# Two weight folds of a four-layer attention and feed-forward kernel moved into the feed-forwards ahead of them

## Chip, cores and metric

One of the eight cores of a Trainium2 chip runs the whole program; everything is one launch. The metric is the device time of one execution in microseconds (us), lower is better. Engines are named as the profile names them: PE is TensorE, DVE is VectorE, ACT is ScalarE, POOL is GpSimd, SP is SyncE, which here issues most DMAs.

## What is computed

The input `x` has 16 rows of 128 tokens with 256 features, the context `ctx` 16 rows of 128 with 64 features. Four layers follow each other, each of an attention and a feed-forward, always on the layer-normed `x` and added to it:

```python
x = x + _L0_xattn_ref(_layernorm(x), ctx, ctx, Wc, bc)
x = x + _L0_ffn_ref(_layernorm(x), ...)        # 8 experts, a top 2 for every output
x = x + _L1_xattn_ref(_layernorm(x), ctx, Wq, w_kc_q, w_kc_kv, W_qr, W_kr, Wo)
x = x + _L1_ffn_ref(_layernorm(x), ...)        # gate and up of 704, rounded to fp8 steps
x = x + _L2_xattn_ref(_layernorm(x), ctx, Wq, w_kc_q, w_kc_kv, W_qr, W_kr, Wo)
x = x + _L2_ffn_ref(...);  x = x + _L3_xattn_ref(...);  x = x + _L3_ffn_ref(...)
```

The change is about the second and the third attention (L1 and L2). Both have 16 heads and a chain of small weight products in front of the scores and behind the values:

```python
q_big = einsum('bshk,hkq->bshq', (hidden_q @ Wq.T).reshape(b, s, H, K), w_kc_q)   # H 16, K 128, q 192
q_r, k_r = einsum('bshq,hqr->bhsr', q_big, W_qr), einsum('bld,hdr->bhlr', kv_rope, W_kr)
attn = softmax(einsum('bhsr,bhlr->bhsl', q_r, k_r))
out  = einsum('bhsd,hkd->bshk', attn @ kv_rope, w_kc_kv).reshape(b, s, H * K) @ Wo.T
```

In L2 `q_big` is turned by position (rope) before `W_qr`. None of the weight products depends on `x`, so the kernel multiplies them together once per launch. That is what is called a fold here.

## The kernel before

A tile is one row of 128 tokens; each phase runs over the 16 tiles. The phases are functions inside `build`, called in turn: `layer0_attn` (A0), `layer0_ffn` (F0), `latent_attn` (A1, the second attention), `layer1_ffn` (F1, the second feed-forward), `rotary_attn` (A2, the third attention), `layer2_ffn`, `layer3_attn`, `layer3_ffn`. Each phase consists of one or more `nc.Block()`s. In a block every engine has its own list of instructions, in the order in which the code issues them, with semaphore waits written out by hand; an engine never passes a waiting instruction. At the end of a block all engines wait for each other. SBUF beyond the fixed tensors is one `arena`, whose parts are placed by hand with `Arena(at).take(n)`; PSUM is `ps`, eight banks of 512 fp32 columns. Every fp32 product runs as two PE instructions, so the profile counts twice what the code says.

**The fold of A1** (lines 1122 to 1171) is a block of its own between F0 and the tiles of A1. SP issues seven loads (7.2 MB). PE makes 32 products of `qr` with `kr` (L1141, contraction 64, 96 columns of weights, 64 moving), which ACT copies to `dm` (L1165); 16 products of `kv` with `wo` (L1147) that become `bf` (L1167); 32 products of `kq` with `dm` (L1153), copied to `mh` (L1169); and 32 products of `wq` with `mh` (L1159), copied to `af` (L1171). `latent_tiles` then begins with the layer norm of tile 0 and the queries from `af` (L1280).

**The fold of A2** (L1363 to L1417) is the same in kind. The loads are 7.7 MB. PE makes for each head and each half `f` a product with 64 columns of weights (L1385, to `da`) and, right behind it, one with 32 (L1386, to `db`); then 16 of `kv` with `wo` (L1391, to `bf`); then 32 of `wq` with `kq` (L1401), two heads at a time, which ACT copies into `af` in two pieces (L1416, L1417). The block of A2's tiles begins with the statistics of tile 0 on DVE (L544), its normalised rows, and the queries (L1548).

**The end of F0.** In step p, PE computes the router logits of tile p (L851, L852) and the expert outputs of tile p - 2 (L859), four quarters each. `shares(j)` (L867) transposes the expert weights, which ACT sums up in `chosen(j)` (L917, eight instructions), after DVE has found the two largest logits. In the last step, p = 17, only tile 15's work is left: `outputs(15, 0)`, `shares(15)`, `outputs(15, 1)`, `biases(15)` (L871), `outputs(15, 2)` and `outputs(15, 3)`. ACT scales every quarter (`scaled`, L908), POOL adds the experts up (L825, L827, L829) and DVE adds the sum to `X` (L947).

**A tile of F1.** PE's order in step i is `rows_turn(i + 1)` (L1810, two transposes), `gate_up(i + 1)` (L1820, eight products), `hidden_turn(i - 1)` (L1829, six transposes), `down(i - 1)` (L1838, six products). ACT's order in step i is `rows_in(i + 1)` (L1883, the copy of the transposed rows), `gate(i)` (L1887, the silu), `scaled(i + 2)` (L1867), `grown(i)` (L1893), `hidden(i - 1)` (L1899 and L1900, the copies of the transposed hidden tile, for which `down` waits). DVE's order is `gate_up(i)` (L1725, L1729), the rows of tile i + 2 (L1706 to L1712), `product(i)` (L1734 to L1740, which waits for `gate(i)`), the rounding of the rows, `result(i - 2)` (L1754, L1756), the rounding of the hidden tile (L1662, L1665), and the statistics of tile i + 4 (L544). PE reads and writes PSUM banks 0 to 5 and 7 in F1; bank 6 is free.

## Time and profile before

| | us |
|---|---|
| median of three timed runs | 2102.13 |
| lowest and highest of them | 2090.48, 2104.6 |
| the profiled execution, its own time | 2093.78 |
| its span, first to last instruction | 2092.0 |
| F0's last instruction on DVE ends, A1's first query product starts | 500.65, 558.77 |
| F1's last instruction on DVE ends, A2's first instruction on DVE starts | 958.04, 1007.83 |

All times of the profile count from the start of the span. A row of a timeline gives the start, the time for which the engine was busy with the group, the engine, the line, what is written and read, the shapes and the number of instructions; in brackets stands how long the engine had been idle and what released it. "PEclk" is the granted clock of TensorE as a share of 2.4 GHz: 1.00 is 2.4 GHz and 0.50 is 1.2 GHz.

### The profile page before, as it was taken

What the parts mean: (1) busy time and instruction counts of PE and PEld (TensorE: products, weight loads), DVE (VectorE), ACT (ScalarE), POOL (GpSimd) and SP (SyncE); (2) the same over time, 40 slices, a digit from 0 to 9 for tenths busy, and PEclk for the clock granted to TensorE, in tenths of its full rate; (3) what the DMA queues carried; (4) which work ended last, traced back from release to release, by engine and by line L of the source; (5) the groups of instructions that cost most, each with busy time, mean ns of one, the idle gap of its engine ahead of it and who ended that gap; (6) DMA issues with size and microseconds to landing.
All of it is one profiled execution on the core that took longest, in us unless ns stands there. A gap on an engine that the chain in (4) does not pass through costs nothing. (4 is left out here: it accounts for less than half of the span.)

```text
span 2092.0 us, 32803 instructions
## 1 busy us (share of the span) xinstructions
PE 1789.1 (86%) x11917; PEld 1197.1 (57%) x11917; DVE 1206.1 (58%) x2483; ACT 840.9 (40%) x3221; POOL 829.2 (40%) x808
## 2 busy tenths in 40 slices
PE   5997999995799995556999999997899889995695
PEld 4663333333777773223888888885454456664572
DVE  5776999993166657992344444444552335555434
ACT  4773544542256653331444444443101046561340
POOL 4662456652064444551444554441000023331445
PEclk8999999996699996555999999996999979995797
DMA  5000000004110000004000000001000000004354
GB/s 227 2 1 1 0 1 0 1 0 113 43 31 2 1 1 1 0 0 151 2 2 2 2 2 2 2 2 62 0 0 1 12 14 1 1 1 175 94 134 131
DMA packets 20339, 63.69 MB, mean 30 GB/s; under 512 B 4148, under 2 KB 12540, under 8 KB 17844
## 3 DMA queue, kind: packets, MB, share of 16 engines
q1 hardware_dynamic: 15812, 49.66, 6.7%
q0 software_dynamic: 4368, 11.93, 2.3%
q8 instruction: 97, 1.59, 0.3%
q14 instruction: 62, 0.51, 0.1%
HBM read 51.21 MB, written 10.35 MB: 29 GB/s over the span
## 5 line engine op out<-in xcount | busy, mean ns | idle before, releaser
L573 ACT ACTIVATE prb<-ps,nmx 128x128 f32<-128x128 f32 x1024 | 361.9, 383 | 127.5 <-DVE nmx L532 127.2
L567 POOL TENSOR_TENSOR prb<-prb,rden 128x512 f32<-128x512 f32 x256 | 265.4, 1042 | 332.7 <-DVE rden L537 332.6
L573 ACT ACTIVATION_READ_ACCUMULATOR prb<-ps,nmx 128x1 f32 x1024 | 227.1, 222 | 0.0
L1442 POOL TENSOR_TENSOR arena<-arena 128x256 f32<-128x256 f32 x192 | 135.3, 730 | 182.1 <-DVE arena L1466 182.1
L541 DVE COPY prT<-ps 128x512 f32<-128x512 f32 x192 | 130.4, 679 | 114.8 <-PE ps L587 113.4
L532 DVE TENSOR_REDUCE nmx<-ps 128x4 f32<-128x512 f32 x256 | 169.7, 679 | 5.2 <-PE ps L1181 3.9
L562 POOL TENSOR_TENSOR RS<-VR,mhalf 128x1 f32<-128x1 f32 x96 | 81.5, 849 | 182.5 <-DVE VR L548 182.4
L587 PE MATMUL ps<-C,prb 128*128 128x128 f32 x768 | 124.0, 285 | 23.7 <-POOL prb L567 13.1
L851 PE MATMUL ps<-arena 128*128 128x512 f32 x256 | 128.7, 626 | 9.1 <-ACT arena L892 9.1
L859 PE MATMUL ps<-arena 128*128 128x512 f32 x256 | 128.5, 628 | 0.0
L2188 PE MATMUL ps<-arena 128*128 128x512 f32 x256 | 121.3, 619 | 4.7 <-DVE arena L2325 4.3
L1192 PE MATMUL ps<-arena,cT 128*128 128x256 f32 x512 | 124.0, 386 | 0.0
L1465 DVE TENSOR_TENSOR arena<-ps,arena 128x512 f32<-128x512 f32 x96 | 66.0, 687 | 95.0 <-PE ps L1548 73.1
L587 PEld LDWEIGHTS ps<-C,prb 128*128 128x128 f32 x768 | 87.2, 144 | 55.3 <-POOL prb L567 35.6
L1192 PEld LDWEIGHTS ps<-arena,cT 128*128 128x128 f32 x512 | 92.3, 190 | 26.4 <-issue 16.4
L544 DVE BATCH_NORM_STATS2 ST<-X 128x6 f32<-128x256 f32 x96 | 40.1, 418 | 111.2 <-PEq L1122 55.0
L1548 PE MATMUL ps<-xnT,arena 128*128 128x128 f32 x768 | 93.2, 276 | 0.5 <-ACT xnT L1494 0.5
L1548 PE MATMUL ps<-arena 128*128 128x128 f32 x768 | 93.2, 276 | 0.0
L1548 PEld LDWEIGHTS ps<-xnT,arena 128*128 128x128 f32 x768 | 89.3, 192 | 2.4 <-ACT xnT L1494 0.7
L1548 PEld LDWEIGHTS ps<-arena 128*128 128x128 f32 x768 | 89.4, 192 | 1.5 <-issue 0.2
L2378 POOL MEMSET arena<- 128x1536 f32 x1 | 1.4, 1383 | 223.6 <-POOLq L2134 223.6
L2188 PEld LDWEIGHTS ps<-arena 128*128 128x128 f32 x256 | 50.2, 199 | 57.0 <-issue 50.0
(359 smaller groups left out, 3703.7 us busy)
## 6 DMA issues: line engine op xcount, KB each, us to landing
y_rows<-prb SPq DMA_DIRECT2D x47, 128.0 KB, 1.8
arena<-in_ctx_pairs SPq DMA_DIRECT2D x4, 1024.0 KB, 7.9
arena<-in_w3gu SPq DMA_DIRECT2D x1, 4096.0 KB, 13.3
X<-in_x SPq DMA_DIRECT2D x1, 2048.0 KB, 8.7
arena<-in_w0r SPq DMA_DIRECT2D x1, 2048.0 KB
arena<-in_w0e SPq DMA_DIRECT2D x1, 2048.0 KB
arena<-in_w1o SPq DMA_DIRECT2D x1, 2048.0 KB, 13.2
arena<-in_w1q SPq DMA_DIRECT2D x1, 2048.0 KB, 23.1
```

Source lines behind the costliest of these rows:

```text
L532: dve.tensor_reduce(nmx[:, heads(b)], four(b), AX.X, ALU.max, negate=True).then_inc(S["mx"], 1)
L541: dve.tensor_copy(prT[:, heads(g % 4), :], four(4)).then_inc(S["prTs"], 1)
L562: pool.tensor_tensor(RS[:, k:k + 1], VR[:, k:k + 1], mhalf[:, :], ALU.pow).then_inc(S["rstd"], 1)
L567: pool.tensor_tensor(PR[k % 2][:, heads(b), :], PR[k % 2][:, heads(b), :], cols(rden[:, heads(b)], P), ALU.mult).then_inc(S["nrm"], 1)
L573: t = act.activation(PR[k % 2][:, h, :], ps[:, b, (h % 4) * P:(h % 4 + 1) * P], ACT.Exp, bias=nmx[:, h:h + 1], accum_out=sums[:, h:h + 1])
L587: t = pe.transpose(ps[:, 4, h * P:(h + 1) * P], PR[k % 2][:, 4 * b + h, :], ident)
L851: pe.matmul(ps[:, q, :], XT4[:, k % 4, c, :], rw[:, (c * 4 + q) * 512:(c * 4 + q + 1) * 512], start=(c == 0), stop=False)
L859: t = pe.matmul(ps[:, 4 + n % 3, :], XT4[:, k % 4, c, :], ew[:, (c * 4 + q) * 512:(c * 4 + q + 1) * 512], start=(c == 0), stop=(c == KC - 1))
L1192: t = pe.matmul(ps[:, bank, 0:D], cT[:, c * P:(c + 1) * P], w[:, c * D:(c + 1) * D], start=(c == 0), stop=(c == 7))
L1442: pool.tensor_tensor(qr[:, u, f, :, :], qc[:, u, f, :, :], qs[:, u, 1 - f, :, :], ALU.add).then_inc(S["qs"], 1)
L1548: t = pe.matmul(ps[:, 4 + g % 2, (2 * f + k) * P:(2 * f + k + 1) * P], af[:, o:o + P], XN[p % 2][:, c, :], start=(c == 0), stop=(c == KC - 1))
L2188: t = pe.matmul(ps[:, z + j, :], wt[:, c * 1024 + f:c * 1024 + f + P], x[c], start=(c == 0), stop=(c == KC - 1))
```

## The change

Both fold blocks disappear.

For A1, the `qr`, `kr`, `kv` and `wo` loads are issued at the start of F0's block, `kq` when F0's logits are done, `wq` when DVE has found tile 15's two largest; the block does not end before both have landed. The 32 products of `qr` with `kr` (now `turned_keys`) stand in F0's last step ahead of `outputs(15, 0)`, the 16 of `kv` with `wo` (`outputs_fold`) ahead of `outputs(15, 3)`. The other two groups, with their copies, stand at the head of A1's tile block, with tile 0's transposes between them.

For A2, the whole fold is cut into 23 units that all use PSUM bank 6. Unit u's products wait until ACT has copied unit u - 1. Units 0 and 1 are 16 products with 64 columns of weights each, now in an order of heads in which the two column halves of the array alternate; unit 2 is the 32 products with 32 columns, in which the four column quarters take turns; units 3 to 6 are four of the `kv`, `wo` products each; units 7 to 22 two of the `wq`, `kq` products each. In step i of F1, unit 2i - 2 stands between `gate_up(i + 1)` and `hidden_turn(i - 1)`, and unit 2i - 1 between `hidden_turn(i - 1)` and `down(i - 1)`; on ACT the copy of unit 2i - 2 stands before `hidden(i - 1)`, that of unit 2i - 1 behind it. So the units lie in steps 1 to 12. `qr`, `kr`, `wq` and `kq` are loaded from the start of F1's block, `kv`, `wo` and the tables once F1's own weights have been transposed.

```diff
 # layer0_ffn, SP
+                    sp.dma_start(R.kr, ins["w1kr"]).then_inc(S["wr"], 16)
+                    for a, b in R.qr:
+                        sp.dma_start(b, ins["w1qr"][:, a * 2 * HQ:a * 2 * HQ + b.shape[1]]).then_inc(S["wr"], 16)
+                    sp.dma_start(R.kv, ins["w1kv"]).then_inc(S["wv"], 16)
+                    sp.dma_start(R.wo, ins["w1o"]).then_inc(S["wv"], 16)
                     clear_stale(sp)
+                    sp.wait_ge(S["lg"], 4 * TILES)
+                    sp.dma_start(R.kq, ins["w1kq"]).then_inc(S["wkq"], 16)
+                    sp.wait_ge(S["net"], 12 * TILES)
+                    sp.dma_start(R.wq, ins["w1q"]).then_inc(S["wq"], 16)
+                    sp.wait_ge(S["wkq"], 16)
+                    sp.wait_ge(S["wq"], 16)
 # layer0_ffn, PE
+                    def turned_keys():
+                        pe.wait_ge(S["wr"], 80)
+                        pe.wait_ge(S["lgs"], 4 * TILES)
...
+                    def outputs_fold():
+                        pe.wait_ge(S["wv"], 32)
+                        pe.wait_ge(S["fs"], 1)
...
                     for p in range(TILES + 2):
                         j = p - 2
+                        if p == TILES + 1:
+                            turned_keys()
                         for q in range(4):
                             if p < TILES:
                                 logits(p, q)
+                            if p == TILES + 1 and q == 3:
+                                outputs_fold()
                             if j >= 0:
                                 outputs(j, q)
 # layer0_ffn, ACT, behind chosen(15)
+                        if p == TILES:
+                            act.wait_ge(S["f"], 1)
+                            act.activation(R.dm, ps[0:HQ, 0:4, :].rearrange("p (c b) (h d) -> p c (b h) d", c=2, d=DC), ACT.Copy).then_inc(S["fs"], 1)
+                    act.wait_ge(S["f"], 2)
+                    act.activation(R.bf.rearrange("p (b n) -> p b n", b=4), ps[:, 0:4, :], ACT.Copy).then_inc(S["fs"], 1)
 # weights1_sp
             sp.dma_start(W.idx, ins["w1idx"]).then_inc(S["idx"], 16)
+            sp.wait_ge(S["fs"], 1)
             sp.dma_start(W.nat["d"], ins["w1down"]).then_inc(S["wd"], 16)
 # latent_tiles, PE (ACT copies mh from banks 0 and 1, af from banks 2 to 5)
+                    for h in range(H):
+                        for c in range(2):
+                            t = pe.matmul(ps[:, h // 8, (h % 8) * DC:(h % 8 + 1) * DC], R.kq[:, c, h, :], R.dm[:, c, h, :], start=(c == 0), stop=(c == 1))
+                    t.then_inc(S["f"], 1)
                     rows_pe(pe, S, 0, S["rh"])
+                    pe.wait_ge(S["fs"], 1)
+                    for c in range(KC):
+                        for h in range(H):
+                            t = pe.matmul(ps[:, 2 + 2 * c + h // 8, (h % 8) * DC:(h % 8 + 1) * DC], R.wq[:, h, c * P:(c + 1) * P], R.mh[:, h, :], start=True, stop=True)
+                    t.then_inc(S["f"], 1)
+                    pe.wait_ge(S["fs"], 2)
                     queries(0, 0)
 # new, for the fold of A2
+        FOLDS2 = 3 + 4 + KC * 8
+        def fold2_pe(pe, S, R, u):
+            if not 0 <= u < FOLDS2:
+                return
+            if u:
+                pe.wait_ge(S["fs"], u)
+            if u < 3:
+                pe.wait_ge(S["wr"], 48)
+                kr = R.kr.rearrange("p (h d) -> p h d", h=H)
+                for f in ((u,) if u < 2 else (0, 1)):
+                    for h in [4 * g + j for g in range(4) for j in (0, 1, 3, 2)]:
+                        i, pp, v = seat(h)
+                        q = R.wqr[h // 8].rearrange("p (h q) -> p h q", h=8)[:, h % 8, f * HQ:(f + 1) * HQ]
+                        m, r = 2 * i + pp, 64 * pp + 32 * v
+                        if u < 2:
+                            t = pe.matmul(ps[DC * v:DC * v + DC, 6, m * DC:(m + 1) * DC], q[:, 0:64], kr[:, h, :], start=True, stop=True)
+                        else:
+                            t = pe.matmul(ps[r:r + 32, 6, (4 * f + i) * DC:(4 * f + i + 1) * DC], q[:, 64:HQ], kr[:, h, :], start=True, stop=True)
...
+            t.then_inc(S["f"], 1)
+        def fold2_act(act, S, R, u):
+            if not 0 <= u < FOLDS2:
+                return
+            act.wait_ge(S["f"], u + 1)
+            if u < 2:
+                t = act.activation(R.da[:, u, :, :], ps[:, 6, :].rearrange("p (m d) -> p m d", d=DC), ACT.Copy)
...
+            t.then_inc(S["fs"], 1)
 # layer1_ffn, PE
                         if i + 1 < TILES:
                             rows_turn(i + 1)
                             gate_up(i + 1)
+                        fold2_pe(pe, S, R, 2 * i - 2)
                         if i >= 1:
                             hidden_turn(i - 1)
+                        fold2_pe(pe, S, R, 2 * i - 1)
+                        if i >= 1:
                             down(i - 1)
 # layer1_ffn, ACT
                         if i < TILES:
                             grown(i)
+                        fold2_act(act, S, R, 2 * i - 2)
                         if i >= 1:
                             hidden(i - 1)
+                        fold2_act(act, S, R, 2 * i - 1)
```

PE's list at the seam of F0 and A1, before. L859 are F0's expert outputs, L867 the shares, L871 the biases, L1141 to L1159 the fold block, L595 the transposes and L1280 the queries of A1's tile 0:

```order
L859 MATMUL ps<-arena 128x512 x6
L867 MATMUL ps<-C,arena 8x128
L859 MATMUL ps<-arena 128x512 x2
L871 MATMUL ps<-arena 128x256
L859 MATMUL ps<-arena 128x512 x4
L810 UNCONDITIONAL_BRANCH
L1135 UNCONDITIONAL_BRANCH
L1141 MATMUL ps<-kfold,prb 96x64 x8
...
L1147 MATMUL ps<-arena 64x256 x16
L1153 MATMUL ps<-arena 128x64 x32
L1159 MATMUL ps<-cT,arena 128x64 x32
```

The same place now. L897, L905 and L909 are the outputs, shares and biases; L916 is `turned_keys` (eight rows, of which the first and the last stand here), L924 `outputs_fold`, L1309 and L1315 the two groups that are left in A1, L1284 the queries:

```order
L916 MATMUL ps<-kfold,cT 96x64 x5
...
L916 MATMUL ps<-kfold,vcur 96x64 x4
L897 MATMUL ps<-arena 128x512 x2
L905 MATMUL ps<-C,arena 8x128
L897 MATMUL ps<-arena 128x512 x2
L909 MATMUL ps<-arena 128x256
L897 MATMUL ps<-arena 128x512 x2
L924 MATMUL ps<-arena 64x256 x16
L897 MATMUL ps<-arena 128x512 x2
...
L1309 MATMUL ps<-prb,arena 128x64 x32
L595 MATMUL ps<-C,xn 128x128 x2
L1315 MATMUL ps<-cT,arena 128x64 x32
```

Of the fold's four groups two have moved ahead of F0's last expert outputs, and two stand in front of the queries as before, in another block.

PE's list in a step of F1, before: `rows_turn`, `gate_up`, `hidden_turn`, `down`.

```order
L1810 MATMUL ps<-arena 128x128 x2
L1820 MATMUL ps<-arena 128x512 x2
L1820 MATMUL ps<-arena 128x192 x2
L1820 MATMUL ps<-arena 128x512 x2
L1820 MATMUL ps<-arena 128x192 x2
L1829 MATMUL ps<-arena 128x128 x5
L1829 MATMUL ps<-arena 64x128
L1838 MATMUL ps<-arena 128x256 x6
```

Steps 1 and 2 now, from the end of step 1's `gate_up` (L1863) on. L1639 are units 0 and 1, L1641 unit 2, L1646 unit 3; L1872 is `hidden_turn`, L1881 `down`:

```order
L1639 MATMUL ps<-kfold,prb 64x64 x8
L1639 MATMUL ps<-kfold,prT 64x64 x8
L1872 MATMUL ps<-arena 128x128 x5
L1872 MATMUL ps<-arena 64x128
L1639 MATMUL ps<-kfold,prb 64x64 x8
L1639 MATMUL ps<-kfold,prT 64x64 x8
L1881 MATMUL ps<-arena 128x256 x6
...
L1641 MATMUL ps<-kfold,prb 32x64 x8
L1641 MATMUL ps<-kfold,prT 32x64 x8
...
L1646 MATMUL ps<-arena 64x256 x4
L1881 MATMUL ps<-arena 128x256 x6
```

Step 1 has 32 products more than before, step 2 has 36, and each of steps 3 to 12 has two to eight.

## Rows read from the trace of the kernel before

**Rows 1.** The page, granted TensorE clock in 40 equal slices of the span.

```profile
PEclk8999999996699996555999999996999979995797
```

**Rows 2.** Windows: stretch, length, busy us (instructions) of PE, PEld, DVE, ACT, POOL, clock.

```profile
509.00:519.50 10.50, 10.28 (x64) 10.28 (x64) 0.00 (x0) 0.00 (x0) 0.00 (x0) 0.50 1.05 339
531.00:538.40 7.40, 7.40 (x35) 7.21 (x34) 0.00 (x0) 0.00 (x0) 0.00 (x0) 0.50 0.00 0
539.50:553.40 13.90, 13.89 (x64) 13.73 (x64) 0.00 (x0) 0.00 (x0) 0.00 (x0) 0.50 0.00 0
850.00:900.00 50.00, 25.62 (x113) 12.80 (x112) 48.04 (x99) 16.95 (x31) 27.64 (x26) 0.57 0.00 0
966.50:990.40 23.90, 23.84 (x128) 14.68 (x128) 0.00 (x0) 0.00 (x0) 0.00 (x0) 0.50 0.62 262
```

**Rows 3.** Timeline from the end of F0 to the first queries of A1.

```profile
500.23 0.42 DVE L947 TENSOR_TENSOR X<-prb,X 128x256 f32<-128x256 f32 x1 [8.31 <-POOL prb L829]
...
519.65 5.76 PE L1147 MATMUL ps<-arena 128*64 128x256 f32 x32
519.75 1.87 ACT L1165 ACTIVATE arena<-ps 96x2048 f32<-96x2048 f32 x1 [24.12 <-PE ps L1141]
...
538.44 1.02 ACT L1169 ACTIVATE cT<-ps 128x1024 f32<-128x1024 f32 x1 [11.10 <-PE ps L1153]
...
553.46 1.88 ACT L1171 ACTIVATE arena<-ps 128x2048 f32<-128x2048 f32 x1 [14.00 <-PE ps L1159]
...
558.77 3.32 PE L1280 MATMUL ps<-xnT,arena 128*128 128x128 f32 x16 [0.47 <-ACT xnT L579]
```

**Rows 4.** Timeline of F0's last tile, on PE.

```profile
473.02 5.42 PE L859 MATMUL ps<-arena 128*128 128x512 f32 x12
...
486.77 0.59 PE L867 MATMUL ps<-C,arena 128*8 128x128 f32 x2 [8.33 <-ACT arena L917]
...
491.06 3.70 PE L859 MATMUL ps<-arena 128*128 128x512 f32 x8
```

**Rows 5.** Timeline from the end of F1 to the first queries of A2.

```profile
957.62 0.42 DVE L1756 TENSOR_TENSOR X<-X,arena 128x256 f32<-128x256 f32 x1
...
996.27 10.67 PE L1401 MATMUL ps<-arena 128*128 128x192 f32 x64
...
1007.83 0.43 DVE L544 BATCH_NORM_STATS2 ST<-X 128x6 f32<-128x256 f32 x1 [49.78 <-PEq L1363]
...
1010.70 5.62 PE L1548 MATMUL ps<-xnT,arena 128*128 128x128 f32 x48 [0.47 <-ACT xnT L1494]
```

**Rows 6.** Timeline of F1, steps 1 to 3.

```profile
814.66 0.98 PE L1829 MATMUL ps<-arena 128*128 128x128 bf16 x6
...
819.41 1.57 PE L1838 MATMUL ps<-arena 128*128 128x256 bf16 x6 [3.76 <-ACT arena L1900]
...
820.91 0.40 PE L1810 MATMUL ps<-arena 128*128 128x128 bf16 x2
...
821.34 0.39 ACT L1883 ACTIVATE arena<-ps 128x256 bf16<-128x256 bf16 x1 [1.99 <-PE ps L1810]
...
822.01 0.79 ACT L1887 ACTIVATE arena<-arena 128x704 f32<-128x704 f32 x1 [0.28 <-DVE arena L1725]
...
822.12 2.51 PE L1820 MATMUL ps<-arena 128*128 128x512 bf16 x8 [0.81 <-DVE arena L1725]
...
824.85 0.89 DVE L1734 TENSOR_TENSOR arena<-arena 128x704 f32<-128x704 f32 x1
...
831.83 0.79 ACT L1887 ACTIVATE arena<-arena 128x704 f32<-128x704 f32 x1 [0.74 <-DVE arena L1725]
...
834.68 0.89 DVE L1734 TENSOR_TENSOR arena<-arena 128x704 f32<-128x704 f32 x1
```

**Rows 7.** DMA issues: tile, queue, count, KB, us from issue to landing.

```profile
arena<-in_w1q SPq DMA_DIRECT2D x1, 2048.0 KB, 23.1
arena<-in_w2o SPq DMA_DIRECT2D x1, 2048.0 KB, 10.7
```

More of the change, by code:

```diff
@@ L1015, in __init__ @@
             def __init__(self, A):
+                self.idb = A.take(P // 2).bitcast(BF16)
+                self.free = A.at
                 self.idx = A.take(FC1).bitcast(I32)
@@ L1023, in __init__ @@
                 self.ri = {n: A.take(FC1) for n in "dgu"}
-                self.idb = A.take(P // 2).bitcast(BF16)
                 self.end = A.at
@@ L1433, in rotary_attn, with _ @@
             with nc.Block() as block:
+                @block.sync
+                def _(sp):
+                    clear_stale(sp)
                 @block.gpsimd
@@ L1633, in _, with __init__ @@
                             scores(p, 1)
+        END_F1 = Down1(Arena(AFTER_A1)).end + (2 * KC * FF1 + FC1 * D) // 2 + 2 * FF1 + D
+        FOLD2 = "wr wv wkq wq tab f fs"
+        class Folded2:
+            NB = 12
+            def __init__(self):
+                W = Down1(Arena(AFTER_A1))
+                A = Arena(W.free)
+                self.bf = A.take(8 * D)
+                self.da = A.take(2 * 8 * DC).rearrange("p (f m d) -> p f m d", f=2, m=8)
+                self.db = A.take(2 * 4 * DC).rearrange("p (f i d) -> p f i d", f=2, i=4)
+                self.tabs = A.take(2 * 2 * 2 * P).rearrange("p (z f w s) -> p z f w s", z=2, f=2, w=2)
+                B = Arena(A.at)
+                self.af = A.take(KC * 2 * self.NB * P)
+                self.afv = self.af.rearrange("p (c f i b n) -> p c f i b n", c=KC, f=2, i=4, b=3)
+                self.wo = B.take(H * D).rearrange("p (h n) -> p h n", h=H)
+                self.kv = B.take(H * DC).rearrange("p (h d) -> p h d", h=H)
+                assert max(A.at, B.at) <= W.end
+                A = Arena(END_F1)
+                self.wq = A.take(H * D).rearrange("p (h n) -> p h n", h=H)
+                self.kq = A.take(H * 2 * HQ).rearrange("p (h q) -> p h q", h=H)
+                self.wqr = [b[:, :, :].rearrange("p h t -> p (h t)")[0:DC, 0:8 * 2 * HQ] for b in (prb, prT)]
+                self.kr = kfold[0:DC, :]
@@ L1645, in layer1_ffn @@
             ws = {"g": A.take(FF1), "u": A.take(FF1), "d": A.take(D)}
+            assert A.at == END_F1
+            R = Folded2()
             A = Arena()
```

221 lines of the change are left out of this document (82 added, 139 removed).

## The prediction

> **What bounds the kernel now.** I read the granted clock by slices first, then the timelines at both seams, then F1. The clock [rows 1] shows the two places of this change at once: slice 9, with the seam of F0 and A1, is at 0.6, and slices 15 to 18, with F1 and the fold behind it, at 0.5 to 0.6; the attentions stand at 0.9. At the first seam, F0's last DVE instruction ends at 500.65 and A1's first queries start at 558.77, so 58.1 us go by in which only the fold runs [rows 3]. At the second, F1 ends at 958.04 and DVE starts A2 at 1007.83: 49.8 us [rows 5]. DVE and POOL do nothing in either. These 108 us are serial, whatever the busy shares of the page say.
>
> F1, into which the A2 fold goes, is bound by DVE: 48.04 us busy in 50, against 25.62 for PE and 16.95 for ACT [rows 2]. Its tiles are 9.83 us apart (product of step 2 at 824.85, of step 3 at 834.68 [rows 6]). So there is room on PE; whether it can be used depends on order, as ACT's `gate(i + 1)` stands behind `rows_in`, which stands behind PE's `down`.
>
> The sum is made against the profiled execution, 2093.78 us, 8.35 below the median of the three timed runs.
>
> **Seam 1, what goes and what stays.** Before: 58.1. What is left ahead of the queries is two groups of products and two copies. L1153 has 128 columns of weights. It runs at the half clock, since PE will have idled for the last additions of F0; 35 of its instructions took 7.40 at clock 0.50, 0.211 each, so 64 take 13.5. L1159 takes 13.9 at the same clock [rows 2]. The copies take 1.02 and 1.88 [rows 3]. With 0.5 for the change of block and 0.3 for three hand-overs this is 31.1, and the seam gives 27.0. Tile 0's statistics, normalisation and transposes go on beside it. Bounds: nothing shows it dearer; if the clock were full for both groups they would take half, 13.7 less.
>
> **Seam 1, what F0 pays.** PE is free from about 476.6 (the x12 group that begins at 473.02 takes 0.43 for one; its last four are `outputs(15, 0)`) until `chosen(15)` lets it go on at 486.77 [rows 4]. `turned_keys` goes in there: 64 instructions at 0.161 (10.28 over 64, clock 0.50 [rows 2]) are 10.3, at full clock half; PE comes from dense work, so I take 7, of which all but a few tenths fits, with `outputs(15, 0)` (four at twice 0.43, 3.4, at the half clock) behind it: until 487.0 against 486.77. ACT's copy of 1.87 follows `chosen(15)` and delays the first scaling, but PE need not wait for that before the fourth quarter. `outputs_fold` is on the path in full: 32 instructions, 5.76 before [rows 3] with most of them at half clock, some 3.4 at the full clock that the outputs on both sides had. That, with 1 for the copy's delay, makes 4.5. Bounds: 3.4, and 9.3 (turned keys at 10.3 push everything by 3.5, the outputs fold takes 5.8). The `bf` copy, 1.88, lies beside POOL's three additions. `wq`, issued at about 475, landed 23.1 after its issue with six loads ahead of it [rows 7]; even so it is there at 498, ahead of the block's end near 505. F0's other loads lie beside 16 tiles. The later `w1down` load (behind the copy of `mh`) is wanted a tile later. Net of seam 1: 27.0 - 4.5 = 22.5.
>
> **Seam 2, what goes.** All of it but the change of block: 49.8 - 0.4 = 49.4 [rows 5]. One thing is lost with it. The fold ended in L1401 at full clock and A2's first 48 query instructions took 5.62, 0.117 each; now PE comes from F1, at clock 0.5 to 0.6 [rows 1, 2]. At 0.217 each (L1159, same weights) all 48 would lose 4.8; A1's own first group, 16 in 3.32 [rows 3], shows that the slow stretch is shorter. I take 2.
>
> **Seam 2, what F1 pays.** First the price of one instruction. At clock 0.50, 96 columns of weights cost 0.161, 128 columns 0.211 to 0.217 [rows 2]: in proportion to the columns, which makes 0.107 for 64. The rows nearest by shape, L1385 and L1386 in alternation, say 0.186 (23.84 over 128 [rows 2]), but there each instruction changes the width of the weights. The halves of the array, now taken in turn, could bring it to half of 0.107. I take 0.107 for units 0 to 2, with 0.055 and 0.186 as the ends.
>
> The Trainium skill speaks to both ends, in TensorEngine Tiling (Array Packing), Key Properties: changing the tiling mode drains the engine, and different tiles can load weights and multiply in parallel. The trace agrees with the first as far as 0.186 stands above proportion. By the second, units 0 to 2 would cost about half of what I take, and F1 would pay 1 us in place of 6. The first speaks against the change too, since every unit that is put between the bf16 products changes the mode twice; no row here prices that alone.
>
> Step 1 [rows 6]: `hidden_turn(0)` began at 814.66. Unit 0 (32 x 0.107 = 3.4) moves it to 818.1; it ends at 819.0. ACT, which turned to `hidden(0)` at about 818.5 (`down(0)`, at 819.41, waited for the end of it), copies unit 0 first, until 819.2 (512 columns, somewhat over half of L1169's 1.02). Unit 1 runs to 822.6, `down(0)` (1.57) to 824.2, `rows_turn(3)` (0.40) to 824.7, `rows_in(3)` to 825.1, `gate(2)` (0.79) to 825.9. DVE wants it at 824.85: 1.1 late. Step 2: `gate_up(3)` (2.5) ends at 827.6, unit 2 (64 x 0.107 = 6.8) at 834.4, `hidden_turn(1)` at 835.4, unit 3 (8 x 0.18 from L1147) at 836.8, `down(1)` at 838.4, then 0.4, 0.4 and 0.8 as before: `gate(3)` ends at 840.0 to 840.4. DVE wants it at 834.68 + 1.1 = 835.8: 4.6 late. With the dearer price of 0.186 the steps are 6.2 and 9.7 late, 15.9 in all; with the cheaper, about 1.
>
> Steps 3 to 12: units 3 to 6 are 1.4 each, units 7 to 22 four instructions each, 0.16 at full clock (10.67 over 64 [rows 5]), 0.33 at half, 1.3. Unit 2i - 2 lies in PE's wait for `hidden`. Unit 2i - 1 waits for ACT's copy of the one before (two pieces, 384 columns, 0.65 by the same row) and ends about as late as the hidden copies allow `down` anyway, so `down` and `rows_turn` behind it move by about 1.5, and `gate(3)`, which has to wait for `gate_up` on DVE anyway, would end at about 833.2 in place of 832.6; DVE wants it at 834.68 [rows 6]. Cover is left, 1.5, and I cost these steps at nothing. If the cover is gone, each microsecond of delay beyond it costs ten. F1 pays 6.
>
> Net of seam 2: 49.4 - 2 - 6 = 41.4.
>
> **Sum.** 22.5 + 41.4 = 63.9; 2093.8 - 63.9 = 2029.9 in the terms of the profiled execution, 2038 in those of the median. I put 2035.
>
> **Rivals.**
> 1. *The dense fold products wake the clock.* In A1's head PE works 27 us nearly without a pause. For it: the attentions run at full clock. Against it: the same L1159 stood at 0.50 for 13.9 us with PE never idle, and L1385 and L1386 for 23.9 [rows 2]. It would give up to 13.7 more: 2021. (The Trainium skill, TensorE: Matmul & The Clock Gate, Part 1: The HAM clock gate, says that the default state is throttled and that activity releases it; by that alone this rival would win, and in the two stretches just named the trace disagrees.)
> 2. *The small units use up the cover.* Per step there are two hand-overs PE to ACT and back more. If PE, ACT and the semaphores take 1.5 more than I count in each of steps 3 to 12, or units 0 to 2 cost 0.186, 10 to 15 us go: 2035 + 13 = 2048. For it: PE idles only before `down`, and ACT stands in line behind it.
> 3. *Slower: F1 becomes bound by the ring PE, ACT, PE.* `gate(i + 1)` would wait behind `rows_in`, `down`, unit 2i - 1, the copy and unit 2i - 2 in each of 12 steps. With 64 us gained elsewhere it decides from 5.5 us a step on; at 6.5 a step it costs 78: about 2115. A unit of four instructions would have to cost four times the 1.3 of the half clock; nothing in the rows does.
> 4. *The loads are not there.* `wo` for A2 is issued at about 801; w2o landed after 10.7 [rows 7], 20 us before unit 3. If it were 30 late, 30 would be lost, 2065, but no row speaks for it.
>
> **Chances.** The forecast 0.70, rival 1 0.10, rival 2 0.17, rival 3 0.02, rival 4 0.01. The range: down to 2018 for rival 1 with cheap units, up to 2056 for rival 2 with F0 at its upper bound (4.8 more) and the scatter of the runs. Faster by over 1% (what a measurement of this kernel can about tell from no change, 21 us) covers all but rival 3 and mishaps: 0.95; within 1% 0.03; slower 0.02.
>
> **What would show it.** In the profile after: A1's queries start about 31 after F0's last DVE instruction, which itself comes 4 to 5 later than 500.65, with L1309 and L1315 at clock 0.50 and about 0.21 each. The DVE instruction of A2 starts within 1 us of F1's last. In F1 `product(2)` waits about 1 and `product(3)` about 5 for ACT, the later ones not at all, and the tiles from step 4 on stay 9.8 apart. L1639 and L1641 are 0.107 apart. I am wrong if F1's later tiles grow, if L1641 runs at 0.17 or more, or if F0's tail grows by more than 9.

## The result, and the profile after

The changed kernel takes 2025.34 us, the median of 4 runs (2020.11 to 2027.04), against 2096.31 (4 runs, 2089.1 to 2104.6): a ratio of 0.9664, 95% interval 0.9636 to 0.9693. The forecast was 2035 with a range of 2018 to 2056. The profiled execution took 2024.94 with a span of 2023.1, that of before 2093.78 and 2092.0. So 68.9 us of span went where the reckoning had 63.9, and the median lies 9.7 below the forecast.

The granted clock by slices comes first, to be laid beside [rows 1]:

```profile
PEclk8998999998699997767999999996999889995897
```

F1 stands at 0.6 to 0.7 where it stood at 0.5 to 0.6, and the slice with the seam of F0 and A1 is still at 0.6. Windows of after, with the columns of [rows 2]:

```profile
475.30:481.00 5.70, 5.70 (x66) 5.59 (x65) 5.59 (x3) 0.84 (x2) 4.55 (x2) 1.00 0.80 328
491.70:495.30 3.60, 3.60 (x33) 2.20 (x32) 0.00 (x0) 0.84 (x2) 0.00 (x0) 1.00 0.00 0
503.70:517.40 13.70, 13.67 (x64) 13.70 (x65) 1.85 (x7) 0.00 (x0) 1.10 (x2) 0.50 0.02 3
518.70:532.60 13.90, 13.88 (x64) 13.72 (x64) 0.00 (x0) 0.00 (x0) 0.00 (x0) 0.50 0.16 52
534.90:543.30 8.40, 7.55 (x34) 7.07 (x34) 0.69 (x1) 0.00 (x0) 0.00 (x0) 0.51 0.01 2
781.30:936.40 155.10, 101.07 (x570) 58.71 (x568) 142.82 (x280) 62.69 (x132) 82.10 (x72) 0.67 0.07 28
793.40:799.20 5.80, 4.78 (x72) 4.15 (x70) 5.11 (x13) 2.62 (x5) 2.03 (x3) 0.50 0.00 0
804.10:805.90 1.80, 1.80 (x65) 1.69 (x64) 1.70 (x6) 0.55 (x1) 0.00 (x0) 0.50 0.00 0
```

Line by line: the turned keys in F0, at full clock and done in 5.6; the outputs fold; A1's two groups, both at 0.50, PE without a pause; A1's first queries, still at 0.50; all of F1; units 0 and 1 with `hidden_turn(0)` between them; unit 2, its 64 instructions in 1.8 us.

The first seam, from F0's end to A1's first queries and its first reduction of scores (compare [rows 3, 4]):

```profile
485.50 0.60 PE L905 MATMUL ps<-C,arena 128*8 128x128 f32 x2 [2.59 <-ACT arena L975]
491.70 3.67 PE L924 MATMUL ps<-arena 128*64 128x256 f32 x32
502.76 0.42 DVE L1010 TENSOR_TENSOR X<-prb,X 128x256 f32<-128x256 f32 x1 [12.11 <-POOL prb L867]
517.65 1.02 ACT L1256 ACTIVATE cT<-ps 128x1024 f32<-128x1024 f32 x1 [17.71 <-PE ps L1309]
532.67 1.88 ACT L1258 ACTIVATE arena<-ps 128x2048 f32<-128x2048 f32 x1 [14.00 <-PE ps L1315]
534.97 3.75 PE L1284 MATMUL ps<-xnT,arena 128*128 128x128 f32 x16 [2.33 <-ACT xnT L579]
539.50 3.78 PE L1284 MATMUL ps<-xnT,arena 128*128 128x128 f32 x16 [0.78 <-DVE rT L1219]
544.42 0.69 DVE L532 TENSOR_REDUCE nmx<-ps 128x4 f32<-128x512 f32 x1 [4.97 <-PE ps L1179]
```

From F0's last addition (ends 503.18) to the queries (534.97) it is 31.8, where it was 58.1. PE idles 2.59 ahead of L905, for which it waits for `chosen(15)`: the turned keys and `outputs(15, 0)` fit into the idle time with that much room left.

F1's steps 1 and 2, and the end of F1 (compare [rows 5, 6]):

```profile
781.33 0.95 DVE L1768 SCALAR_TENSOR_TENSOR arena<-ps,arena 128x704 f32<-128x704 f32 x1 [3.53 <-PE ps L1863]
793.51 1.12 PE L1639 MATMUL ps<-kfold,prb 64*64 64x64 f32 x16
794.42 1.06 PE L1639 MATMUL ps<-kfold,prT 64*64 64x64 f32 x16
795.42 0.96 PE L1872 MATMUL ps<-arena 128*128 128x128 bf16 x6
801.52 0.78 ACT L1933 ACTIVATE arena<-arena 128x704 f32<-128x704 f32 x1
803.12 0.89 DVE L1777 TENSOR_TENSOR arena<-arena 128x704 f32<-128x704 f32 x1
804.13 0.65 PE L1641 MATMUL ps<-kfold,prb 64*32 64x64 f32 x16
804.56 0.65 PE L1641 MATMUL ps<-kfold,prT 64*32 64x64 f32 x16
806.78 1.97 PE L1646 MATMUL ps<-arena 128*64 128x256 f32 x8
810.48 0.78 ACT L1933 ACTIVATE arena<-arena 128x704 f32<-128x704 f32 x1
812.97 0.89 DVE L1777 TENSOR_TENSOR arena<-arena 128x704 f32<-128x704 f32 x1
935.91 0.43 DVE L1799 TENSOR_TENSOR X<-X,arena 128x256 f32<-128x256 f32 x1
936.87 0.43 DVE L544 BATCH_NORM_STATS2 ST<-X 128x6 f32<-128x256 f32 x1 [0.53 <-PEq L1709]
939.99 6.81 PE L1490 MATMUL ps<-xnT,arena 128*128 128x128 f32 x48 [0.47 <-ACT xnT L1436]
```

"First G" is F1's first instruction on DVE (L1768, at 781.33), which scales the gate of tile 0. `product(2)` (L1777) starts 21.79 behind it; before it was 21.84 (824.85 against 803.01). `product(3)` follows after 9.85 with no idle time in front of either: neither waits for ACT. ACT's `gate(2)` (L1933) ends at 802.30, 0.82 ahead of `product(2)`, where before it ended 2.05 ahead (822.80 against 824.85 [rows 6]): the units used 1.2 of that cover and left the rest. F1, from its first G to its last addition, takes 155.01 against 155.03. Behind it A2 starts after 0.53 in place of 49.79.

Where the span went, before against after: 1.3 less up to F0's last tile; F0's tail, counted from its last `X<-ps` addition, 3.8 more (13.29 for 9.48); seam 1 26.3 less; A1's start from its queries to its first reduction 2.15 more (9.45 for 7.30); seam 2 49.26 less; A2's start 1.43 more (9.86 for 8.43 from the DVE start to the first product behind the queries, L1507 now and L1565 before); the rest 0.6 more. Together 68.9.

### The profile page after: what moved, and what is told of

Read it like the earlier page. It is cut to its first block and busy times, and to the rows that moved or that the text cites. A ratio compares the mean times of both kernels' runs of the same rounds, so it can differ in the third digit from the quotient of the medians.

```text
span 2023.1 us, 32812 instructions
## 1 busy us (share of the span) xinstructions
PE 1767.1 (87%) x11917; PEld 1187.5 (59%) x11917; DVE 1206.0 (60%) x2483; ACT 838.7 (41%) x3225; POOL 828.6 (41%) x808
## 5 line engine op out<-in xcount | busy, mean ns | idle before, releaser
L587 PE MATMUL ps<-C,prb 128*128 128x128 f32 x768 | 123.5, 284 | 24.0 <-POOL prb L567 12.9
L897 PE MATMUL ps<-arena 128*128 128x512 f32 x256 | 129.0, 628 | 0.0
L1190 PEld LDWEIGHTS ps<-arena,cT 128*128 128x128 f32 x512 | 92.3, 190 | 26.4 <-issue 16.4
L606 PE MATMUL ps<-prT,arena 128*32 128x128 f32 x1024 | 81.6, 281 | 0.5 <-DVE prT L541 0.4
```

The source lines that it names most:

```text
L587: t = pe.transpose(ps[:, 4, h * P:(h + 1) * P], PR[k % 2][:, 4 * b + h, :], ident)
L606: t = pe.matmul(ps[r:r + 32, 5, (b // 2) * P:(b // 2 + 1) * P], stationary(c, b, v), prT[:, 4 * b + 2 * c + v, :], start=(v == 0), stop=(v ...
L897: t = pe.matmul(ps[:, 4 + n % 3, :], XT4[:, k % 4, c, :], ew[:, (c * 4 + q) * 512:(c * 4 + q + 1) * 512], start=(c == 0), stop=(c == KC - 1))
L1190: t = pe.matmul(ps[:, bank, 0:D], cT[:, c * P:(c + 1) * P], w[:, c * D:(c + 1) * D], start=(c == 0), stop=(c == 7))
```

## The experiments

Two things were open: why F1 paid nothing for units that were priced at 6 us, and whether the full clock can be had back at A1's head. Some medians lie close together, and from A2's first reduction to the end the profiled executions took from 1054 to 1062 with the same code. So the verdicts below rest on distances within a trace, and on medians only where these differ by more.

**The two halves apart.** `only_seam1` has the first fold spread over F0 and A1's head, and the second as before, in its own block; `only_seam2` the reverse. In `only_seam1` the changed kernel loses these and gets the old fold block back, `only_seam2` likewise on the other side:

```diff
-fold2_sp(sp, S, R)
-fold2_pe(pe, S, R, 2 * i - 2)
-fold2_pe(pe, S, R, 2 * i - 1)
-fold2_act(act, S, R, 2 * i - 2)
-fold2_act(act, S, R, 2 * i - 1)
```

```diff
-turned_keys()
-outputs_fold()
```

> The kernel before with only the first fold moved (as in the changed kernel); the fold of the third attention keeps its block. Theory (the two seams add up, F1 pays nothing): 19 to 22 us less than before, read from the two traces as 26.3 for the seam, less 3.8 in F0's last tile and less 2.2 in the first tile of A1 at the half clock. Rival (part of the gain at the second seam hangs on the first, or the other way round): a gain more than 5 us off that.

> The kernel before with only the second fold moved, spread over F1's tiles as in the changed kernel; the first fold keeps its block. Theory: F1 keeps its 155.0 us from its first to its last DVE instruction and the whole is 47 to 48 us less (49.3 for the seam, less 1.4 in the first tile of A2). Rival, as the prediction had it: F1 grows by 6 and the gain is about 41.

Measured: `only_seam1` 2079.78 against 2098.39, ratio 0.9884 (0.9831 to 0.9937), 18.6 less; `only_seam2` 2046.2, ratio 0.9745 (0.9708 to 0.9781), 52.2 less. The two make 70.8, and the whole change made 71.0, which is closer than the intervals of the two (some 11 and 8 us either way) allow one to conclude. The traces say it better: the first seam takes 31.8 in `only_seam1` as well and the second 0.5 in `only_seam2`, and nothing shows that the halves touch each other. In `only_seam2` F1 took 155.12, so it is not seam 1 that hides F1's price; F1 gets no longer either way. In `only_seam1` F0's tail was 15.36 in the one profiled execution, 2.1 more than in the changed kernel and in all others with the same F0; its outputs (L897, 3.78 for four) ran at the half clock there.

**The price of an instruction, in the old kernel.** Three kernels change only how the first 128 instructions (64 products, two instructions each) of A2's fold are ordered in their block of before, all else as before. `split_alt` takes all with 64 columns of weights first, then all with 32, heads in the changed kernel's order:

```diff
-for f in range(2):
-    for h in range(H):
-        t = pe.matmul(... q[:, 0:64] ...)
-        t = pe.matmul(... q[:, 64:HQ] ...)
+for wide in (True, False):
+    for f in range(2):
+        for h in [4 * g + j for g in range(4) for j in (0, 1, 3, 2)]:
+            t = pe.matmul(... q[:, 0:64] ...) if wide else pe.matmul(... q[:, 64:HQ] ...)
```

`split_nat` does so with the heads in order, and `mixed_alt` has the changed kernel's order of heads with the two widths in alternation as before.

> The kernel before, whose second fold keeps its own block, but with all the products of 64 columns of weights (L1385) ahead of all those of 32 (L1386), and the heads in the order 0, 1, 3, 2 of each four, in which the halves (and quarters) of the array take turns. Before, the 128 instructions took 23.9 us, 0.186 each. Theory (order alone makes them cheap, whatever stands around them): 0.057 and 0.027 each as in the changed kernel, 5.4 us for the 128, so the kernel is 18 us faster than before, still with the fold in a block of its own. Rival (they are cheap in F1 because something else there differs, such as the clock or PE's queue filled ahead): 10 us or more for the 128, a gain below 13 us.

> The kernel before, its second fold in its own block, with the products of 64 and of 32 columns in separate groups as in the last kernel but the heads in the old order 0, 1, 2, 3, in which every second head stays in the half of the one ahead. Theory W (the change of width is dear): 8 us or less for the 128 instructions. Theory H (neighbours in the same half are dear): 12 us or more.

> The kernel before with the 64-column and the 32-column product of each head next to each other as before, and only the order of heads changed to 0, 1, 3, 2. Theory W (a change of width from one instruction to the next is what is dear): 0.18 each, 23 us for the 128, as before. Theory H (neighbours in the same half of the array are what is dear): clearly cheaper, 0.12 or less each, 15 us or less for the 128.

Measured, from F1's end to A2's DVE start: before 49.79, `mixed_alt` 49.74, `split_alt` 36.87, `split_nat` 36.83; `split_alt` 2084.66, ratio 0.9936 (0.9914 to 0.9958), the other two with one run each 2085.21 (`split_nat`) and 2089.13 (`mixed_alt`). The windows of `mixed_alt` and then of `split_alt`:

```profile
968.00:993.00 25.00, 24.27 (x130) 14.94 (x132) 0.00 (x0) 0.27 (x1) 0.00 (x0) 0.50 0.62 263
```

```profile
970.00:976.00 6.00, 5.54 (x128) 5.18 (x128) 0.00 (x0) 0.16 (x1) 0.00 (x0) 0.50 1.03 438
985.60:997.80 12.20, 12.13 (x64) 11.87 (x64) 0.00 (x0) 8.29 (x30) 0.00 (x0) 0.87 0.00 2
```

128 instructions in 5.5 us, at the same half clock at which they took 23.84 in alternation. Neither of the two orders of heads is worth more than the other, alone or with the split. What was dear is the change from a wide product to a narrow one and back, which came at every product, that is at every second of the 128 instructions: 18.3 us for 63 changes, 0.29 each. With the width the PSUM bank changed too (0 or 1 for the wide products, 2 for the narrow ones), and no run separates the two. `dense_groups`, below, speaks against the bank: its single dummies write another bank than the products on both sides of them, and the products behind such a dummy start 0.21 after it (524.11 and 524.32), the time of the dummy alone. Yet only 12.9 of some 18 us came through. The timeline of `split_alt` shows the rest:

```profile
975.12 0.65 PE L1389 MATMUL ps<-kfold,prT 64*32 64x64 f32 x16
976.10 4.80 PE L1394 MATMUL ps<-arena 128*64 128x256 f32 x32 [0.33 <-DMA arena<-in_w2o]
985.64 12.13 PE L1404 MATMUL ps<-arena 128*128 128x192 f32 x64 [4.73 <-issue]
```

PE is done at 980.9 and stands for 4.73. The load of `wq`, for which L1404 waits, was issued at 966.29 and landed 19.3 later, at 985.6, which is when L1404 begins (the row itself names no releaser): the new bound is a transfer that had been hidden. The last group then starts at a lower clock (12.13 for the 10.67 of [rows 5]).

**What F1 can carry.** `thrice_012` issues the products of units 0 to 2 three times over, `thrice_small` those of units 3 to 22; the results are the same.

```diff
-for f in ((u,) if u < 2 else (0, 1)):
+for f in 3 * ((u,) if u < 2 else (0, 1)):
```

```diff
-for h in range(4 * (u - 3), 4 * (u - 3) + 4):
+for h in 3 * list(range(4 * (u - 3), 4 * (u - 3) + 4)):
...
-for h in (2 * m, 2 * m + 1):
+for h in 3 * (2 * m, 2 * m + 1):
```

> The changed kernel with the products of units 0, 1 and 2 made three times over (same result, same place), so that these units take 5.7, 5.7 and 5.4 us in place of 1.9, 1.9 and 1.8. The prediction's reckoning of steps 1 and 2, with these prices put in: product(2) late by 5.5 and product(3) by 3.2, F1 longer by about 8.7, and nothing lost from step 4 on. Rival (PE's work in F1 hides up to what DVE leaves free over the whole phase, not step by step): 11.2 us more of PE work against some 50 us of PE's idle time in F1, nothing lost.

> The changed kernel with the products of units 3 to 22 made three times over, so that each of steps 3 to 12 carries some 3 to 6 us of them in place of 1 to 2. Theory (cover of about 1.5 us a step for the chain PE, copy, PE, down, rows, gate, as reckoned in the prediction): steps 3 to 12 grow by 1 to 2 us each, F1 by 10 to 20. Rival (the cover is larger, the wait for product is met anyway): F1 grows by less than 5.

`thrice_012`: F1 162.93, 7.9 more; 2034.41, ratio 0.9681 (0.9636 to 0.9726). Its timeline: `down(0)`, ACT's `gate(2)`, and `product(2)` and `product(3)` on DVE:

```profile
804.59 1.57 PE L1881 MATMUL ps<-arena 128*128 128x256 bf16 x6
806.81 0.78 ACT L1933 ACTIVATE arena<-arena 128x704 f32<-128x704 f32 x1
807.62 0.89 DVE L1777 TENSOR_TENSOR arena<-arena 128x704 f32<-128x704 f32 x1 [4.87 <-ACT arena L1933]
820.42 0.89 DVE L1777 TENSOR_TENSOR arena<-arena 128x704 f32<-128x704 f32 x1 [3.83 <-ACT arena L1933]
```

Here DVE does wait for ACT's `gate`, at `product(2)` for 4.87 and at `product(3)` for 3.83, so `product(3)` starts 39.54 behind the first G where it was 31.67 before: 7.9 late, and after that nothing more is lost. This is the pattern that the prediction had drawn for the change itself. Its way of reckoning a step stands; with three times the measured work it gives a loss of the right size (8.7 expected, 7.9 measured), and with the work once it gives none.

`thrice_small`: F1 155.8, 0.8 more; 2026.6, ratio 0.9653 (0.9605 to 0.9701). F1 in its window:

```profile
782.00:937.90 155.90, 108.06 (x752) 75.97 (x760) 143.02 (x280) 62.24 (x132) 82.24 (x72) 0.83 0.07 28
```

192 instructions more by the code (752 recorded against 570) cost 0.8 in all, where 10 to 20 had been expected. The cover is not larger than the prediction had read it. Before, `gate` ended 2.05 to 2.06 ahead of `product` in every one of steps 2 to 12; in the changed kernel it is 1.71 in step 3 (810.48 and 0.78, against 812.97) and between 1.5 and 2.1 in steps 4 to 12. In `thrice_small` it is used up once, in step 3:

```profile
813.55 0.78 ACT L1933 ACTIVATE arena<-arena 128x704 f32<-128x704 f32 x1
814.36 0.89 DVE L1777 TENSOR_TENSOR arena<-arena 128x704 f32<-128x704 f32 x1 [0.59 <-ACT arena L1933]
```

DVE waits 0.59 there, `product(3)` starts 32.31 behind the first G in place of 31.64, and in the later steps 0.3 to 1.9 of cover is left. What the expectation had too high is what the added products make late. The mean clock in F1 is 0.56 before, 0.67 after and 0.83 here, so the bf16 products of a step take less (`down` took 0.94 in steps 2 and 3, for 1.57 at the half clock), and PE is busy only 7.0 longer than in the changed kernel.

**The half clock at A1's head.** The changed kernel idles on PE from 497.3 to 503.7, and everything from there to the first queries runs at 0.50. The clock of this stretch differs between traces of the same code, too. In the old block it rose during `kv` with `wo` (0.89 from 523.5 to 525.5), `kq` with `dm` (L1153) began at full clock, and it fell back while PE worked on:

```profile
527.50:531.00 3.50, 3.50 (x31) 3.50 (x31) 0.00 (x0) 0.00 (x0) 0.00 (x0) 0.96 0.02 5
562.88 2.05 PE L1280 MATMUL ps<-xnT,arena 128*128 128x128 f32 x16 [0.78 <-DVE rT L1219]
```

In the traces of before and `mixed_alt` that group took 10.9 and the old seam 58.1; in those of `only_seam2`, `split_alt` and `split_nat` it took 13.8 to 13.9 and the seam 60.7 to 61.1. So the 26.3 of seam 1 is counted against the shorter of the two; against the longer it would be 29. The second row is A1's second 16 queries before, in 2.05 where the changed kernel needs 3.78. In the trace of `thrice_small`, whose code up to there is that of the changed kernel, they took 2.05 as well:

```profile
542.02 2.05 PE L1284 MATMUL ps<-xnT,arena 128*128 128x128 f32 x16 [0.78 <-DVE rT L1219]
```

What sets the moment of the rise there was not found. The next kernels add dummy products (bf16, 128 partitions, 512 columns, 0.22 us each at full clock, 0.43 at half) whose results nobody reads:

```diff
+def dense(pe, bank, n):
+    for _ in range(n):
+        pe.matmul(ps[:, bank, :], C[:, 0:64].bitcast(BF16), C[:, 0:256].bitcast(BF16), start=True, stop=True)
...
+pe.wait_ge(S["sc"], 4 * TILES - 2)
+dense(pe, 5, 26)
```

`dense_tail` has 26 of them in PE's idle time at F0's end (the last two lines).

> The changed kernel with 26 products of 128 rows, 128 columns of weights and 512 moving columns in bf16, whose result nobody reads, put at the end of PE's list in F0, where PE idles for 6.4 us. Theory (PE's idle time is what drops the clock to 0.50 at the head of A1, and the fold's products with 64 moving columns cannot hold it up): the first 3 to 5 us of L1309's group run at 1.00, then it is 0.50 again; the group takes 11 to 12 in place of 13.9, the kernel is 2 us faster, which is at the edge of what can be told. Rival (once up the clock stays): both groups take about 7 and the kernel is 14 faster.

F0's tail was 13.30, so they cost nothing there; A1's first reduction came 37.1 behind F0's end in place of 41.2; 2022.89, ratio 0.9617 (0.9579 to 0.9655). The first group, L1315 in this kernel, began at full clock and lost it again:

```profile
506.60:508.60 2.00, 1.92 (x17) 1.95 (x18) 1.18 (x5) 0.00 (x0) 0.55 (x1) 1.00 0.02 8
508.60:510.60 2.00, 2.00 (x20) 2.00 (x20) 0.66 (x3) 0.00 (x0) 0.55 (x1) 1.00 0.05 6
510.60:512.60 2.00, 2.00 (x15) 2.00 (x14) 0.00 (x0) 0.00 (x0) 0.00 (x0) 0.67 0.00 0
512.60:516.40 3.80, 3.80 (x19) 3.80 (x19) 0.00 (x0) 0.00 (x0) 0.00 (x0) 0.50 0.00 0
```

PE worked without a pause while the clock fell. The next two kernels set single dummies among the fold's products and a few in the two waits for ACT's copies, one with the 26 of F0's tail and one without:

```diff
 t = pe.matmul(... R.kq[:, c, h, :], R.dm[:, c, h, :] ...)
+if h % 2 and h < H - 1:
+    dense(pe, 6, 1)
 rows_pe(pe, S, 0, S["rh"])
+dense(pe, 6, 5)
...
 t = pe.matmul(... R.wq[:, h, c * P:(c + 1) * P], R.mh[:, h, :] ...)
+if h % 4 == 3 and (c, h) != (1, H - 1):
+    dense(pe, 6, 1)
...
+dense(pe, 6, 9)
```

> On top of dense_tail (the 26 dense bf16 128x512 dummy products in PE's idle time at F0's end), 30 single dummies of the same form stand inside A1's two groups of fold products (one behind every 2 heads of the first group, every 4 products of the second) and 14 of them in the two waits for ACT's copies between and behind the groups; they write a bank that nobody reads. In dense_tail the first group began at clock 1.00 (20 products in 2.0 us) and fell to 0.50 after 4 to 5 us. Theory K (the small fold products are what lets the clock fall, and a dense product among every few of them holds it): the first group takes 64 x 0.10 + its dummies x 0.22, about 8 to 9.5 us, the second the same instead of 13.9, and A1's first queries run at 1.00; A1's first reduce stands about 8 to 10 us nearer to F0's end than in the changed kernel (41.2 there, 37.1 in dense_tail): 31 to 33; after F0's tail has paid its 3, the time is 2014 to 2019 (changed kernel 2025). Theory L (a few dense products among them change nothing): the clock falls within the first group as in dense_tail, each dummy costs 0.43 in the second group, and the time is 2026 to 2033.

> Only the 44 dummies inside A1's two groups and in their waits, none in F0's tail: the first group begins at clock 0.50 as in the changed kernel (13.88). Theory K: the dummies raise the clock within the first group or in the wait behind it, so that the second group takes 8 to 9.5 instead of 13.9 and the first queries run at 1.00; F0's tail is as in the changed kernel; about 2018 to 2022. Theory L: both groups stay at 0.50 and pay 0.43 for each dummy in them: 2030 to 2036.

By the edit there are seven single dummies in each group, 14 in all, and not the 30 of the text; with the 14 in the waits `dense_groups` has 28, not 44. `dense_all`: 2017.94, ratio 0.9616 (0.9579 to 0.9654), first reduction 33.4 behind F0's end. `dense_groups`: 2024.63, ratio 0.966 (0.962 to 0.97), 36.3 behind. Timeline of `dense_groups` on PE, the last of the first group and the start of the second:

```profile
518.55 1.81 PE L1313 MATMUL ps<-prb,arena 96*128 96x64 f32 x8
520.58 2.34 PE L790 MATMUL ps<-C 128*128 128x512 bf16 x5
522.71 1.56 PE L1322 MATMUL ps<-cT,arena 128*128 128x64 f32 x8
524.11 0.38 PE L790 MATMUL ps<-C 128*128 128x512 bf16 x1
524.32 1.00 PE L1322 MATMUL ps<-cT,arena 128*128 128x64 f32 x8
```

Neither theory holds whole. In the first group the single dummies did nothing: in `dense_groups` it stood at 0.50 for all of its 16 us, and in `dense_all` it fell from full to half within some 3 us in spite of them. But after the five in a row the second group ran at full clock (8 instructions in 1.00 for 1.81) to its end, and so did the queries (2.02 for 3.75).

The last two ask whether the dummies inside the groups do anything at all. `dense_second` leaves out those of the first group, `dense_waits` those of both, and keeps only 14, in the two waits. Against `dense_groups`, the first edit is in both, the second in `dense_waits` alone:

```diff
-if h % 2 and h < H - 1:
-    dense(pe, 6, 1)
...
-if h % 4 == 3 and (c, h) != (1, H - 1):
-    dense(pe, 6, 1)
```

> The changed kernel with dense bf16 128x512 dummy products in A1 only where dense_groups showed them to hold the clock: 5 in the wait for ACT's first copy, 15 inside the second group (one behind every 4 products), 9 in the wait behind it; none in F0's tail and none in the first group. Theory M (the 5 in a row raise the clock, those inside hold it, those in the first group only cost): the first group takes 13.9 at 0.50 as in the changed kernel (16.3 with its 7 dummies in dense_groups), the second about 8.2 with its dummies (8.5 and 8.2 in dense_groups and dense_all), the queries run at 1.00: A1's first reduce stands 33 to 34.5 behind F0's end (41.2 in the changed kernel, 36.3 in dense_groups), time 2016 to 2020. Theory N (the dummies in the first group were needed for the rise): the second group stays at 0.50 and pays 0.43 for each dummy: 2030 or more.

> As dense_second without the 15 dummies inside the second group. Theory M: the second group begins at 1.00 and falls to 0.50 within some 5 us, as the first group did in dense_tail (9.7): 9 to 10.5 for it, first reduce 35 to 37 behind F0's end, 2018 to 2023. Theory O (once raised it stays without dummies): 6.9 for it, first reduce 32 to 33 behind F0's end, 2015 to 2018.

Here too the dummies inside the second group are seven, not 15. `dense_second`: 34.5 behind F0's end, 2027.54, ratio 0.9667 (0.9641 to 0.9694). `dense_waits`: 32.6 behind, 2023.18, ratio 0.9656 (0.9633 to 0.968). Timeline of `dense_waits`:

```profile
509.85 13.88 PE L1313 MATMUL ps<-prb,arena 96*128 96x64 f32 x64 [6.44 <-PEq L841]
524.38 1.91 PE L790 MATMUL ps<-C 128*128 128x512 bf16 x4 [0.22 <-issue]
526.09 7.51 PE L1320 MATMUL ps<-cT,arena 128*128 128x64 f32 x64
535.92 2.02 PE L1288 MATMUL ps<-xnT,arena 128*128 128x128 f32 x16 [0.39 <-ACT xnT L579]
```

With 14 dummies in time in which PE has nothing to do, the second group takes 7.51 in place of 13.9 and needs none inside it. The clock rises behind the row of dense products and stays up through the fold's own. The dummies of `dense_second` inside the group only cost. (Of the kernels without the dummies in the waits, none has the second group above 0.50.)

The distance is 8.6 shorter, but the time is not shown to be: against one kernel before the intervals of the changed kernel (0.9636 to 0.9693), of `dense_waits` and of `dense_second` lie over each other, and the latter's median is even 2 higher. `dense_all` has the lowest median of all (2017.94), and its interval too overlaps a little. Of the 8.6, 1.4 is given back in the trace: from A2's DVE start to its first reduction it takes 26.4 in `dense_waits` and `dense_groups` and 26 to 26.2 in the other two, for 24.96 in the changed kernel. The rest lies in stretches whose code is the same: in `dense_waits` F0's last tile comes 6.1 later than in the changed kernel, and the stretch from A2's first reduction to the end is 5.3 shorter. What these hang on is open.

## Why the prediction was right, and where its steps missed

- **The serial stretches.** Both seams were read rightly as time in which nothing but the fold runs. Seam 2 gave 49.26 of 49.4, seam 1 26.3 of 27.0. That 26.3 is against a trace with a short old block; against the longer ones it would be 29. What stays of seam 1 is 31.8 for 31.1, with both groups at clock 0.50 as forecast (13.7 and 13.9) and the copies at 1.02 and 1.88.
- **F0's tail** grew by 3.8 for 4.5. The turned keys ran at full clock, 0.084 each as against the 0.161 of [rows 2], and with `outputs(15, 0)` behind them were done 2.6 ahead of `chosen(15)`; the outputs fold took 3.67 for 3.4. What was put on top for ACT's copy was mostly not there: 3.67 of the 3.8 is the outputs fold itself.
- **F1: the term that failed.** 6 us forecast, 0.0 measured, which is more than the whole miss of the sum. The failed step is the price of one instruction of units 0 to 2, 0.107. It was made by proportion from wider weights, with 0.055 and 0.186 as ends. Measured at clock 0.50 it is 0.057 for units 0 and 1 (16 in 0.91 between the starts of two rows), close to the lower end, and 0.027 for unit 2 (16 in 0.43), below it. With these, `down(0)` starts 17.97 behind the first G (799.30) for 19.6 in the reckoning. That is 1.6 sooner and not twice that, as unit 1 has to wait for ACT's copy of unit 0 at either price. Unit 2 ends another 5 sooner, and both "late" turn into early: 0.8 ahead for `product(2)`, 1.7 for `product(3)`. `thrice_012` shows that the steps were otherwise reckoned rightly. The upper end was the price of alternating the widths, which `split_alt` and `mixed_alt` show to be no price of the product itself. The prediction says that each instruction changed the width there; it was each product, so every second instruction.
- **The rule on tiles.** The prediction weighed two sentences of the Trainium skill, TensorEngine Tiling (Array Packing), Key Properties, and took a price between them. The first is borne out: with a change of width at each product an instruction costs 0.186, without it 0.043 (23.84 and 5.54 for the same 128). The second fits the numbers: 0.057 and 0.027 are half of what proportion gives for 64 and 32 columns (0.107 and 0.054); but no run put all products on one tile, so that is argued. `split_nat` speaks against it: half of its wide products stay in the half of the array of the one ahead, and 16 instructions took 0.85 between the starts of two rows, as in `split_alt`. Why the small products are this cheap stays open. The forecast by the second rule, "F1 would pay 1 us in place of 6", was the better one. The first was said to speak against the change; in step 1 the group changes once into the units and once out, and between the start of unit 0 and that of `hidden_turn` lie 1.91 us for 32, so these changes are worth tenths at most.
- **The cover** of 1.5 that was to be left in steps 3 to 12 was read rightly: 1.5 to 2.1 measured. So was the conclusion that nothing is paid there. Rival 2, which gave 13 us to that ring, was not near: three times the small units cost 0.8.
- **A1's cold start was left out.** The prediction reckoned A2's (2; measured 1.43) but took A1's queries as before. They ran at 0.50 twice over (3.75 and 3.78 for 16, before 3.32 and 2.05): 2.15. PE came to them at the half clock before, too, and in `thrice_small` the second 16 took 2.05 behind the same head, so the loss is one of when the clock rises, and its cause stays open.
- **Rival 1**, that the dense fold wakes the clock, didn't come: both groups stood at 0.50. Its prize was there, though. In the trace about half of it can be had (the second group in 7.51 for 13.9 in `dense_waits`), and what ran just before the clock rose there was a few bf16 products of 512 columns behind each other.
- **Rivals 3 and 4** had no part: no step of F1 was bound by the ring, and L1646 waits for no load at its first use (806.78).

In the terms of the sum: 63.9 forecast, 68.9 of span measured. F1 makes +6.0, F0's tail +0.7, A2's start +0.6, seam 1 -0.7, seam 2 -0.1, A1's start -2.15, and what has nothing to do with the change (the drift ahead of F0's tail, the rest) +0.7: +5.0 in sum. That A1's start took back a third of what F1 gave was luck, and brought the sum nearer than its terms were. The other half of the 9.7 between forecast and median is the step from 2029.9, where the sum comes out, to 2035. It allowed for the 8.35 by which the profiled execution lay below the median of before; with the fourth run that median fell from 2102.13 to 2096.31, and the changed kernel's lies 0.4 from its profiled execution.

Of the signs that the prediction named, the 31 behind F0's end, L1309 and L1315 at 0.50, A2 within 1 us of F1 and tiles 9.8 apart came. The waits of 1 and 5 at `product(2)` and `product(3)` and the 0.107 of L1639 and L1641 did not, and F0's end came 2.5 later, not 4 to 5, as 1.3 was saved ahead of its tail.

## What to carry to other kernels

A serial stretch that stands between two blocks is worth its whole length once its products find a place in a block that another engine bounds; the price is set by what the insertion makes late on the path, not by its busy time. So read for each step how long the result that it delays has been waiting when it is used (2.05 us here). Take the price of a small product from rows with the same sequence of shapes: grouped by shape, these cost a quarter of what they cost in alternation. And after shortening one stretch look at what was hidden beneath it, as the load in `split_alt`.

## What was not expected of the hardware

- Instructions of 64x64 and 64x32 weights at the half clock: 0.057 and 0.027 each when grouped, 0.186 when the width changes at every product; the two orders of heads make no difference.
- The fp32 fold products with 64 moving columns did not raise the clock from 0.50 in 14 us of unbroken work, nor did, in the first group, one dense product behind every eight of their instructions; four or five dense products in a row in front of the second group did, and that group then kept the full clock to its end, 7.5 us. In the old block the clock rose during the fp32 products with 256 moving columns. The first group, with 96 rows of weights, lost a full clock within 5 us, in the old block as in `dense_tail` and `dense_all`. Why the one group holds it and the other not was not settled; they differ in the rows of their weights and in accumulating over two products.
- More work on PE can go with shorter products beside it: F1's mean clock went from 0.56 to 0.67 and to 0.83 as products were added, and its length stayed within 0.8.
